# Split keys, queries and last down products into three single passes, and add zero-weight passes around score products

## The edit

Keys and queries of all groups are made in three fp32r passes, from a high and a low part of the weights (split once per layer on GpSimd) and of the normalized input (split once per phase, the high part on ScalarE, the low part on GpSimd). The down products of the last phase are made in three fp32r passes too: the low and high parts of their weights are stored ahead by nine more split pieces, their chunk's load is six blocks in place of five, and each chunk's hidden values are split by ScalarE (high) and VectorE (low). Ahead of each of the eight pairs of score products, for groups 1 to 6 and 32 to 36, TensorE makes three or two passes of a 128x128 block of zeros with the constants' first 512 columns, into the bank of the heads' output, where that bank's state allows it. Times in PLAN are moved.

```diff
-PIECES = [(l, m, c) for l in range(2) for c in range(0, CHUNKS[l], PIECE) for m in range(2)]
+PIECES = [(l, m, c) for l in range(2) for c in range(0, CHUNKS[l], PIECE) for m in range(2 + l)]
+BUSY = ((-1, 5, 3), (30, 35, 2))
+def busy(g):
+    return sum(k for a, b, k in BUSY if a <= g - LEAD < b)
+def parted(p):
+    return p == PHASES - 1
...
-                    if p < NB:
-                        wait(pe, "p_h", p + 1)
-                    else:
-                        wait(pe, "hr0", p - NB + 1)
+                    wait(pe, "a_lo", p + 1)
                     m = take(kind, n, k + "_r", n + 1)
                     c = (A_K if k == "k" else A_Q) + t * P
-                    mm(m, aw[:, c:c + P], h_of(p), start=True, stop=True).then_inc(S[kind], 1)
+                    w = awh[:, c:c + P], awl[:, c:c + P]
+                    mm(m, w[0], ahi[:, :], start=True, stop=False)
+                    mm(m, w[1], ahi[:, :], start=False, stop=False)
+                    mm(m, w[0], alo[:, :], start=False, stop=True).then_inc(S[kind], 1)
...
                 elif kind == "strips":
                     g, u = divmod(n, PAIRS)
+                    if busy(g) and (heads_at < 0 and g > 0 or heads_at >= 0 and heads_at % QUADS < QUADS - 1):
+                        if n == PAIRS:
+                            pe.wait_ge(S["still"], 2)
+                            wait(pe, "p_cent", NB)
+                        for k in range(busy(g)):
+                            mm(ps[:, B_PV, :], zero[:, :], some[:, :], start=(heads_at < 0 and k == 0),
+                               stop=(heads_at < 0 and k == busy(g) - 1))
...
-                    mm(ps[:, B_ACC, :], wl[:, n % RING, 4, :].bitcast(F32), sil[:, sil_slot(n), :], start=(c == 0),
-                       stop=(c == CHUNKS[layer(p)] - 1)).then_inc(S["dn"], 1)
+                    acc, end = ps[:, B_ACC, :], c == CHUNKS[layer(p)] - 1
+                    if parted(p):
+                        mm(acc, wl[:, n % RING, 4, :], hi[:, n % HIR, :], start=(c == 0), stop=False)
+                        mm(acc, wl[:, n % RING, 5, :], lo[:, n % HIR, :], start=False, stop=False)
+                        last = mm(acc, wl[:, n % RING, 5, :], hi[:, n % HIR, :], start=False, stop=end)
+                    else:
+                        last = mm(acc, wl[:, n % RING, 0, :].bitcast(F32), sil[:, sil_slot(n), :], start=(c == 0), stop=end)
+                    last.then_inc(S["dn"], 1)
...
+                elif kind == "a_hi":
...
+                    nc.scalar.activation(ahi[:, :], h_of(n), ACT.Copy).then_inc(S["a_hi"], 1)
...
+                elif kind == "a_lo":
+                    pool.wait_ge(S["a_hi"], n + 1)
+                    nc.gpsimd.tensor_tensor(alo[:, :], h_of(n), ahi[:, :].bitcast(F32), ALU.subtract)\
+                        .then_inc(S["a_lo"], 1)
...
+                elif kind == "part_hi":
...
+                    nc.scalar.activation(hi[:, n % HIR, :], sil[:, sil_slot(n), :], ACT.Copy).then_inc(S["x_hi"], 1)
...
+                elif kind == "part_lo":
...
+                    ve.tensor_tensor(lo[:, n % HIR, :], v, hi[:, n % HIR, :].bitcast(F32), ALU.subtract)\
+                        .then_inc(S["x_lo"], 1)
```

More of the change, by code:

```diff
@@ L50 @@
 WBR = 4
+HIR = 4
 SETS = 3
@@ L98, in weighed, with parted_chunks @@
     return routed0(p) + c - SHARED[layer(p)] + 1
+def parted(p):
+    return p == PHASES - 1
+def parted_chunks(n):
+    return max(n - chunk0(PHASES - 1), 0)
 def quad_buffer(kq):
@@ L133, in window @@
     return LEN0 * HALF + GAP + LEN1 * (GROUPS + 1 - HALF) + 8.0 + LENT * (w - GROUPS - 1), LENT
[L138 to L143, removed]
+PLAN = [{"k": -0.581, "q": -0.474, "set0": 0.225, "set1": 0.332, "set2": 0.424, "set3": 0.498, "set4": 0.601,
+         "set5": 0.7, "set6": 0.792, "set7": 0.887, "shift": 0.84, "pv": 3.421, "out": 1.112, "out_tr": 0.784,
+         "v": 0.062, "a_tr": 0.2, "proj": 0.3, "mean": 0.433, "var": 0.586, "route": 0.754,
+         "route_exp2": 1.202, "route5": 1.29, "w_tr": 1.376, "gate": 0.01, "gate_step": 0.039, "up": 0.6,
+         "up_step": 0.179, "weigh": 3.0, "down": 3.001, "late": 0.0, "part": 2.8},
+        {"k": -0.607, "q": -0.499, "set0": -0.4, "set1": -0.285, "set2": -0.17, "set3": -0.033, "set4": 0.075,
+         "set5": 0.185, "set6": 0.3, "set7": 0.415, "shift": 2.768, "ln": 0.493, "ln_step": 0.128, "pv": 5.071,
+         "out": 0.963, "out_tr": 0.9, "v": 0.204, "a_tr": 0.103, "proj": 0.124, "mean": 0.317, "var": 0.5,
+         "route": 0.66, "route5": 0.896, "w_tr": 1.201, "mean0": -3.675, "var0": -3.356, "gate": 0.01,
+         "gate_step": 0.038, "up": 0.356, "up_step": 0.064, "weigh": 1.519, "down": 4.373, "late": 0.0},
+        {"score": 0.008, "score_step": 0.133},
+        {"gate": 0.252, "gate_step": 0.042, "up": 0.635, "up_step": 0.128, "weigh": 2.271, "down": 2.969,
+         "late": 0.0, "part": 2.8},
+        {"gate": 0.049, "gate_step": 0.111, "up": 0.208, "up_step": 0.112, "weigh": 6.0, "down": 5.0,
+         "late": 0.0, "part": 2.6},
+        {"k": -0.607, "q": -0.58, "set0": -0.4, "set1": -0.285, "set2": -0.17, "set3": -0.045, "set4": 0.075,
@@ L151 @@
[L151 to L156, removed]
+         "route": 0.685, "route5": 0.954, "w_tr": 1.042}]
@@ L326, in program @@
         put(a + 1.6, "norm0", p)
+    put(-61.4, "aw_part", 0)
+    put(-61.2, "aw_part", 1)
     a = window(HALF - 1 - LEAD)[0] + LEN0 * max(PLAN[0]["k"], PLAN[0]["q"]) + 1.5
@@ L329, in program @@
     put(a + 4, "aw_scale", 0)
+    put(a + 4.1, "aw_part", 2)
+    put(a + 4.2, "aw_part", 3)
+    put(-60.4, "a_hi", 0)
+    put(-60.0, "a_lo", 0)
+    for p in range(1, PHASES):
+        z = plan(p)
+        w, d = window(NG * p - LEAD)
+        u, e = window(NG * p - LEAD - 1)
+        a = u + e * max(plan(p - 1)["k"], plan(p - 1)["q"]) + 2.0
+        k = w + d * min(z["k"], z["q"])
+        if p == NB:
+            a = max(a, window(28)[0] + 15.6)
+        elif p > NB:
+            a = max(a, window(NG * p)[0] + d * PLAN[1]["var0"] + 3.6)
+        put(a, "a_hi", p)
+        put(max(a + 0.7, min(a + 0.35 * e, k - 2.5)), "a_lo", p)
     for p in range(PHASES):
@@ L344, in program @@
             put(up + 0.9, "hidden", n)
+            if parted(p):
+                put(up + 1.7, "part_hi", n)
+                put(up + z["part"], "part_lo", n)
             put(up + z["down"], "down", n)
@@ L370 @@
                 "var1": ("rstd1", "norm1", "h_hi", "h_lo"), "route_mm": ("route1",), "w_tr": ("w_copy", "w_store"),
-                "gate": ("silu",), "up": ("hidden", "down")}
+                "gate": ("silu",), "up": ("hidden", "part_hi", "part_lo", "down")}
 def settle(at):
@@ L384, in settle @@
             for name in (kind,) + SHARED_BANKS[kind]:
-                at[name, n] += late
+                if (name, n) in at:
+                    at[name, n] += late
             todo.append((at[kind, n], kind, n))
@@ L424, in sem @@
             return ctx.enter_context(nc.semaphore(name))
-        NCH = chunk0(PHASES)
         w_rows = nc.dram_tensor("w_rows", [PHASES, max(EXPERTS), TOK], F32, kind="Internal").ap()
         x1T = nc.dram_tensor("x1T", [NB, P, TOK], F32, kind="Internal").ap()
-        wsc = nc.dram_tensor("wsc", [sum(CHUNKS), P, 5, P], F32, kind="Internal").ap()
+        wsc = nc.dram_tensor("wsc", [sum(CHUNKS), P, 7, P], F32, kind="Internal").ap()
         ffw = [(ffg, ffu, ffd0), (ffg1, ffu1, ffd1)]
@@ L440, in bass_adaln_two_layers_kernel @@
         aw = sb("aw", [P, A_O])
+        awh = sb("awh", [P, A_V], F32R)
+        awl = sb("awl", [P, A_V], F32R)
+        ahi = sb("ahi", [P, TOK], F32R)
+        alo = sb("alo", [P, TOK], F32R)
         wo = sb("wo", [P, 2, P])
@@ L488, in bass_adaln_two_layers_kernel @@
         shr = sb("shr", [P, TOK], F32R)
+        zero = sb("zero", [P, P], F32R)
+        some = sb("some", [P, TOK], F32R)
         o = sb("o", [P, TOK])
@@ L510, in bass_adaln_two_layers_kernel @@
                  "st_mm p_r sq_p y_p ln_p ex_p pv o_c o_tr o_rc o_n a_tr a_ev proj xa_in xa1 xa2 "
-                 "xn_in mom0 cent0 sqd0 logv0 rstd0 norm0 hr0 aw_in scaled "
+                 "xn_in mom0 cent0 sqd0 logv0 rstd0 norm0 hr0 aw_in scaled aw_h aw_l a_hi a_lo "
                  "mom1 cent1 sqd1 logv1 rstd1 norm1 hr1 hhir hlor rt_mm rt_d rt_e w_c w_tr w_r w_out "
-                 "g_mm sil_r t_r u_mm h_r dn xf x_out").split()
+                 "g_mm sil_r t_r u_mm h_r x_hi x_lo dn xf x_out").split()
         S = {n: sem(n) for n in names}
@@ L618, in emit @@
                         sp.nop(nofuse=True)
-                        wait(sp, "down_in", 16 * len(PIECES) // 2)
+                        wait(sp, "down_in", 16 * sum(CHUNKS) // PIECE)
                         sp.nop(nofuse=True)
@@ L622, in emit @@
                     sp.nop(nofuse=True)
-                    sp.dma_start(wl[:, n % RING, :, :].bitcast(F32), wsc[c + CHUNKS[0] * layer(p), :, :, :])\
-                        .then_inc(wl_in[n % RING], 16)
```

(44 more changed lines are left out.)

34 lines of the change are left out of this document (17 added, 17 removed).

## What the kernel has to compute

```python
qkv = x @ Wqkv
attn = softmax(q @ k.T * scale)            # layer 0; layer 1: stablemax3 in its place
out = (attn @ v) @ Wproj + bproj
x = x + ga * out
probs = softmax(h @ router)                # layer 0: top 2 of 8, layer 1: top 4 of 32 and a shared part
y = sum over experts of w_e * ((silu(h @ gate_e) * (h @ up_e)) @ down_e)
x = x + gb * y
```

## Baseline

| | |
|---|---|
| median of 3 runs (lowest to highest) | 2244.83 us (2241.26 to 2248.65) |
| profiled execution, its own time | 2248.06 us |
| its span | 2246.3 us |
| PE busy | 1982.6 us, 88% |
| ACT busy | 1631.4 us, 73% |
| DVE busy | 1551.6 us, 69% |
| POOL busy | 686.3 us, 31% |
| mean granted TensorE clock | 0.954 of full speed |
| chain that ended last, by engine | PE 59%, DVE 19%, ACT 12%, issue 7%, DMA 2%, POOL 1% |
| DMA | 262.04 MB, mean 117 GB/s |

### Profiler output for the unedited kernel

One profiled execution on the slowest core, in us unless ns is written; L12 is line 12 of the kernel. 1 busy time (PEld: TensorE's weight loads), 2 busy tenths in 40 slices (PEclk: granted clock), 3 DMA queues, 4 the chain that ended last, 5 costly groups with the idle time before them and its releaser, 6 DMA issues.

```text
span 2246.3 us, 27647 instructions
## 1 busy us (share of the span) xinstructions
PE 1982.6 (88%) x8784; PEld 917.8 (41%) x8784; DVE 1551.6 (69%) x2352; ACT 1631.4 (73%) x1718; POOL 686.3 (31%) x572
## 2 busy tenths in 40 slices
PE   6778989888898887777899998998998998999999
PEld 2223434333343333323344444444444444444456
DVE  5666676676666666767778778777777787786443
ACT  4456666666666664787888888897888888888932
POOL 1203233323333231121333233232331433333335
PEclk8669999999999998889999999999999999999999
DMA  4212243424243332021253443453452643444656
GB/s 133 77 64 73 79 121 93 126 84 126 88 119 109 105 95 61 29 84 34 85 175 117 132 150 119 126 184 91 141 170 80 178 126 118 153 125 137 191 163 205
DMA packets 153486, 262.04 MB, mean 117 GB/s; under 512 B 14912, under 2 KB 48576, under 8 KB 153344
## 3 DMA queue, kind: packets, MB, share of 16 engines
q1 hardware_dynamic: 152048, 259.07, 37.6%
q10 hardware_dynamic: 1296, 1.20, 0.2%
HBM read 241.73 MB, written 21.89 MB: 117 GB/s over the span
## 4 chain that ended last, share of the span: by engine, by line
PE 59%; DVE 19%; ACT 12%; issue 7%; DMA 2%; POOL 1%; DVEq 0%; ACTq 0%; SPq 0%; POOLq 0%
PE ps L915 14%; PE ps L905 8%; DVE mx L1215 7%; PE ps L842 6%; PE ps L813 6%; PE ps L907 6%; PE ps L906 6%; PE ps L781 4%; DVE sil L1299 4%; ACT pr L1011 3%; ACT pr L1017 2%; ACT sil L1079 2%; PE ps L826 2%; DVE pr L1244 1%; ACT pr L1035 1%
## 5 line engine op out<-in xcount | busy, mean ns | idle before, releaser
L1215 DVE TENSOR_REDUCE mx<-ps 128x2 f32<-128x1024 f32 x512 | 625.0, 1222 | 196.4 <-PE ps L813 192.8
L688 POOL TENSOR_TENSOR sil<-sil,wbr 128x512 f32<-128x512 f32 x384 | 485.4, 1285 | 587.4 <-ACT sil L1079 381.6
L905 PE MATMUL ps<-hhi,wl 128*128 128x512 f32 x832 | 488.8, 588 | 46.9 <-DVE kst L1196 19.4
L915 PE MATMUL ps<-sil,wl 128*128 128x512 f32 x832 | 455.7, 630 | 21.4 <-DVE sil L1299 17.5
L1299 DVE TENSOR_TENSOR sil<-sil,ps 128x512 f32<-128x512 f32 x416 | 284.8, 685 | 178.0 <-PE ps L907 169.7
L1009 ACT ACTIVATE pr<-ps 128x1024 f32<-128x1024 f32 x256 | 261.9, 1023 | 179.2 <-PE ps L819 176.0
L1079 ACT ACTIVATE sil<-ps 128x512 f32<-128x512 f32 x416 | 248.0, 598 | 175.9 <-PE ps L907 170.4
L813 PE MATMUL ps<-kst,qst 32*128 32x512 f32 x1024 | 269.6, 521 | 114.6 <-DVE mx L1215 47.3
L907 PE MATMUL ps<-hhi,wl 128*128 128x512 f32 x832 | 332.1, 399 | 0.0
L906 PE MATMUL ps<-hlo,wl 128*128 128x512 f32 x832 | 331.8, 399 | 0.0
L1244 DVE SCALAR_TENSOR_TENSOR pr<-pr,ps 128x1024 f32<-128x1024 f32 x256 | 310.5, 1213 | 30.5 <-ACT pr L1011 30.1
(11 more groups left out here) (163 smaller groups left out, 1675.7 us busy)
## 6 DMA issues: line engine op xcount, KB each, us to landing
wl<-wsc SPq DMA_DIRECT2D x416, 320.0 KB, 3.0
wbr<-w_rows SPq DMA_DIRECT2D x320, 256.0 KB, 3.8
wsc<-sil SPq DMA_DIRECT2D x52, 256.0 KB, 3.4
sil<-in_ffg SPq DMA_DIRECT2D x13, 256.0 KB, 3.2
wsc<-in_ffd SPq DMA_DIRECT2D x13, 256.0 KB, 3.8
sil<-in_ffu SPq DMA_DIRECT2D x13, 256.0 KB, 3.8
pr<-in_xT SPq DMA_DIRECT2D x8, 256.0 KB, 2.7
xa<-in_xT SPq DMA_DIRECT2D x8, 256.0 KB, 3.3
```

The costliest lines, as they stand in the source:

```text
L688: nc.gpsimd.tensor_tensor(v, v, wbr[:, e % WBR, :], ALU.mult).then_inc(S["t_r"], 1)
L905: mm(m, w[0], hhi[:, p % 2, :], start=True, stop=False)
L915: mm(ps[:, B_ACC, :], wl[:, n % RING, 4, :].bitcast(F32), sil[:, sil_slot(n), :], start=(c == 0), stop=(c == CHUNKS[layer(p)] - 1)).then_i ...
L1215: ve.tensor_reduce(mx[:, n // PAIRS % 2, q, j:j + 2], ps[:, score_bank(n):score_bank(n) + 2, :], AX.X, ALU.max).then_inc(S["s_red"], 1)
```

## Forecast, written ahead of the run

TensorE was taken to bound most of the span and the last phase's experts. Gains of 15 + 5 + 10 + 3 = 33 us gave a forecast of 2212 us, range 2188 to 2234.

## On the chip

Change in run time: +0.49%.

The changed kernel takes 2254.69 us (median of 20 runs, 2249.25 to 2264.14) where the kernel before takes 2244.77 us (20 runs): the ratio is 1.0049, with a 95% interval of 1.0039 to 1.0060. It is slower by about 11 us (9.9 by the two medians); the upper end of the predicted range, 2188 to 2234 us, was missed by 21 us.

The account below looks back on a forecast made before the run.

Parts of the forecast that it names:

- Early zero passes lift the clock and win 10 us: Early windows, clock 0.57: work shrinks about 35 us over some 140, up to 144 passes add 33, partly idle; 10 gained.
- The rival that I named for a slower kernel: Clock not lifted; 224 zero passes of about 0.4 us add some 50 us net to TensorE: about 2275 us; slower: 0.07.
- Zero passes around the change of layer win 3 us, 80 passes falling mostly into idle time: Around the layer change, clock 0.75: ScalarE is busy 32.33 of 40 us, so a higher clock frees only 3 us.
- Three passes for keys and queries save 22 us of TensorE's work, two thirds of which shows: 15 us: 128 key and query products, each 0.17 us shorter in three passes: 22 us less TensorE work, about 15 us gained.
- off the path: Key and query splits: about 16 short operations each on ScalarE and GpSimd, claimed not to delay the kernel.
- The last phase's down products give 6 us, less 1 for the last split: Last phase's experts: 36 three-pass down products give 6 us, the last chunk's split takes about 1 back: 5 us.

## Looking back

### Why the prediction was wrong

The forecast was 33 us faster, to 2212 us; measured were 2254.69 us against 2244.77, 11 us slower by the ratio of 1.0049.

**The main cause** of the slower kernel is two costs, one that the forecast had as a gain and one that it did not have at all. The zero-weight passes make the kernel slower: with them taken out the changed kernel took 6.7 us less (uncertainty about 4), with only those of groups 1 to 6 taken out 7.9 us less, and put alone on the kernel before they cost 3.6 us (0.4 to 7.0). And one stall: moving a single DMA issue, the load of one piece of weights, ahead of the store of the routing weights gave 5.2 us back (uncertainty about 5; 5.3 us in the trace of that stretch). With both taken out the kernel ran in 2241.04 us where the kernel before took 2243.61, so these two explain the whole of the loss. That the kernel did not become 33 us faster has a third reason as large: the split of keys and queries, put at 15 us, was worth nothing.

**"Early zero passes lift the clock and win 10 us"** was the step that failed worst: they cost 7.9 us, with an uncertainty of about 4. The clock did rise (0.57 to 0.78 between 108 and 131 us, 0.93 in four of the six windows from 60 to 201 us), and a pass of 512 columns steps by 0.43 us where the granted clock is 0.50 and by 0.23 us where it is 1.00. The Trainium skill, page TensorE: Matmul & The Clock Gate, section Wait — 56ns, not 53.3ns?, has back-to-back passes of 512 columns start 426.7 ns apart on the slow clock and 215.7 ns apart on the fast one, which agrees. But between 60 and 201 us, the stretch of these passes, the clock saved at most 26 us of TensorE's busy time (109.5 to 83.3 us of other work) while the passes took 36.0 us. The forecast put 35 us against 33 and then let part of the passes go free in idle time. The saving was mis-sized, and there was too little idle time in the right place: TensorE's waits for the maximum and the exponential were 19.2 us in all without the passes, and 7.6 us of them stayed. The passes stand in TensorE's order directly ahead of the score products that VectorE and ScalarE wait for, and in the chain of work that ended last they hold 16.5% of that stretch, 23.3 us. The rival that I named for a slower kernel (the clock does not rise, 2275 us) did not happen either: the clock rose and it was slower all the same.

**"Zero passes around the change of layer win 3 us, 80 passes falling mostly into idle time"**: they bring nothing and cost nothing measurable. The changed kernel with these alone was as fast (ratio 1.0014) as the one with none (1.0019). Only 32 of the 80 ran, since the condition on the bank of the heads' output lets no more through (of the 144 early ones 117 ran), and whether they lifted the clock is not shown: between 910 and 950 us it reads 0.84 in the changed kernel, and 0.75, 0.79 and 0.91 in three kernels without them. So this run does not settle what 80 passes would do.

**"Three passes for keys and queries save 22 us of TensorE's work, two thirds of which shows: 15 us"**: put alone on the kernel before, the split measured a ratio of 1.0009 (0.9994 to 1.0024), so nothing. The saving on TensorE is real, but its busy share of 89 to 93% was taken to say that its work sets the pace. A float32 product in the middle of a step lies beside VectorE's maximum of 1.23 us, and the step from one score product to the next was 1.82 us with the long product and with the short ones; the idle time behind it rose from 0.26 to 0.42 us. Over the span TensorE's idle time until the maximum was done rose from 47.3 to 59.0 us. Besides, the first key product now waits for the splits on GpSimd, which puts the first group 4 us back. That the splits were "off the path" did not hold at the start.

**"The last phase's down products give 6 us, less 1 for the last split"** held in the trace: from the last group's queries to the end it is 231.3 us in the changed kernel and 237.4 with the float32 products put back, 6.1 us where the forecast had 5. A chunk takes 2.04 us for 2.24. The Trainium skill, page FP8 and Floating Point Precision, section TensorE Precision Notes, gives a true float32 product four passes; here one steps by 0.86 us (the chunk's 2.24 us less six passes) against 0.227 for a pass, which agrees (3.8). At the very end TensorE stands idle for 1.0 us behind the last split, as forecast. Over the whole kernel the repeated runs give 1.3 us by the ratios, with an uncertainty of about 5, and 6.1 us by the medians, so they do not show the 6 us by themselves.

**Not seen at all: the order.** The forecast has no term for the moved planned times. Put alone on the kernel before, all of them together cost a ratio of 1.0009 (0.9996 to 1.0022), nothing that can be measured. But one of them, 0.024 of a window's length in the time of a transposition, put the store of the routing weights and its spreads ahead of a load that GpSimd needed, and the late load stopped three engines one after the other: GpSimd (2.78 us), VectorE (4.07 us) and TensorE (3.84 us). In the five kernels whose list has the load behind that store, the step from one group of heads to the next there takes 27.2 to 29.1 us, in the six that have it ahead 23.8 to 26.1 us.

In sum, forecast and outcome are 44 us apart: about 20 by the zero passes (13 forecast, about 7 lost), 15 to 17 by the split of keys and queries and 5 by the stall. The few us that are left lie within the uncertainties.

What stays open: around the change of layer (groups 30 to 39) the profiled executions of the changed kernel and of the one with the planned times of before took 314.8 and 315.1 us, those of the kernels with the load moved and without zero passes 309.5 and 310.3. These are single executions, in a stretch where the granted clock goes up and down, and no run isolates it.

### What to carry to other kernels

A busy share of 90% of an engine does not say that its work sets the step: look at whether the next instruction of the loop starts when this engine is free or when another's result comes, and take as the gain only what the idle time behind the shortened piece does not swallow. Here 22 us less work on an engine that was busy for 89 to 93% gave nothing. Filler work that raises a clock must fit into idle time at its own price; if it stands ahead of instructions that other engines wait for, set its busy time against the busy time that the clock gives back before adding it. Where one planned order feeds several in-order queues, compare the queues' lists before and after a change: one transfer behind another store cost about 5 us here, nearly what the shorter tail won.

### What the runs showed that was not expected

- The new planned times moved time between stages without changing the total: with them alone on the kernel before, 942.2 us for 937.4 in the stretch of layer 1 (groups 39 to 63 of the 64), and 405.2 us for 409.9 in layer 0 (groups 8 to 24).
- A stop of 3.84 us in TensorE's work was followed by products at half the clock (granted clock 0.50 between 621 and 624 us, two float32 halves in 2.08 us for 1.12), so part of what a stall costs comes after it. The step between two groups of heads in which it falls grew by 4.7 us in all (29.1 us for 24.4 in the kernel before).
